# Graph network on one core: edge probabilities spread over the own-edge mask by four scalar operations instead of one broadcast product

## The edit

The one product of `pr`, spread over the four edges of a group, and the mask, spread over the 256 (group, head) pairs, is replaced by four operations, one for each edge of a group. Each takes the 256 probabilities, multiplies them by one column of the mask (a scalar for each partition), and writes every fourth element of `a_tok`. The values written are the same. Only the last of the four signals.

```diff
             def softmax(b, v):
                 ov = own_sc[:].rearrange("p (n e) -> p n e", e=EG)
                 av = a_tok[:].rearrange("p (n e) -> p n e", e=EG)
-                own = own_edge[:].unsqueeze(1).to_broadcast([P, G * H, EG])
                 dve.wait_ge(soft, 8 * b + 1)
...
                 dve.wait_ge(soft, 8 * b + 7)
 
-                nc.vector.tensor_tensor(av, pr[:].rearrange("p g h -> p (g h)").unsqueeze(2).to_broadcast([P, G * H, EG]),
-                                        own, ALU.mult).then_inc(soft, 1)
+                for e in range(EG):
+                    last = nc.vector.tensor_scalar(av[:, :, e], pr[:].rearrange("p g h -> p (g h)"),
+                                                   own_edge[:, e:e + 1], None, ALU.mult)
+                last.then_inc(soft, 1)
```

## The program it belongs to

```python
Q = (node_features @ Wq.T + bq).reshape(-1, 8, 32)      # K, V the same
scores = jnp.einsum('ehd,egd->ehg', Q[src], K[tgt]) * scale
attn = jax.nn.softmax(scores, axis=-1)
msg = jnp.einsum('ehg,egd->ehd', attn, V[tgt]).reshape(-1, 256)
msg = msg + edge_emb[edge_types]
out_e = msg @ Wo.T + bo
messages = jax.ops.segment_sum(out_e, src, num_segments=N_NODES)
...
x = x + messages            # first layer
x = x + L1_gnn(h, ...)      # second layer: relation products, segment sum, relu
```

## Baseline

| what | value |
|---|---|
| median of 3 runs | 3493.55 us (3488.05 to 3497.69) |
| the profiled execution's own time | 3495.38 us |
| its span in the profile | 3493.5 us |
| busy share of the span: PE, DVE, ACT, POOL | 81%, 83%, 77%, 74% |
| granted clock of TensorE, mean | 0.953 of full speed |
| changed operation (DVE, a_tok<-pr,own_edge), 98 of them | 1225 ns each, first start at 67.9 us, last at 1872.7 us |
| POOL gathers of the first edge stage, 784 of them | 816.9 us in all, 1042 ns each |
| POOL scatters of that stage, 196 + 196 of them | 324.6 + 324.3 us in all, 1656 and 1655 ns each |
| transfers by the DMA queue of the indirect DMAs | 26.2% of 16 engines' span |

### Its profile

One profiled execution on the slowest core, in us unless ns is written; L12 is line 12 of the kernel. 1 busy time (PEld: TensorE's weight loads), 2 busy tenths in 40 slices (PEclk: granted clock), 3 DMA queues, 4 the chain that ended last, 5 costly groups with the idle time before them and its releaser, 6 DMA issues. The chain is left out here.

```text
span 3493.5 us, 112179 instructions
## 1 busy us (share of the span) xinstructions
PE 2824.0 (81%) x41360; PEld 2036.2 (58%) x41360; DVE 2902.3 (83%) x7825; ACT 2680.0 (77%) x6427; POOL 2580.5 (74%) x2030
## 2 busy tenths in 40 slices
PE   3799989888988888888886687787777787776766
PEld 2677777777777777777775344344434444343665
DVE  5688888888888888888874688888888888886998
ACT  3688888888888888888884577777777777775776
POOL 7777777777777777777773678888888888886332
PEclk9899999999999999999997899999999999998788
DMA  7644444444444444444443333333333333333787
GB/s 262 182 85 84 84 85 85 86 86 83 85 84 84 84 84 85 83 82 85 82 81 53 76 41 41 41 41 41 40 41 41 41 41 40 41 41 44 261 296 269
DMA packets 356660, 311.77 MB, mean 89 GB/s; under 512 B 61884, under 2 KB 315601, under 8 KB 355896
## 3 DMA queue, kind: packets, MB, share of 16 engines
q0 software_dynamic: 150528, 128.58, 26.2%
q1 hardware_dynamic: 203054, 180.37, 17.1%
q10 hardware_dynamic: 2954, 1.61, 0.2%
HBM read 156.06 MB, written 128.47 MB: 81 GB/s over the span
## 5 line engine op out<-in xcount | busy, mean ns | idle before, releaser
L499 POOL DMA_INDIRECT hg<-in_x,gather_idx x784 | 816.9, 1042 | 238.9 <-issue 237.0
L1492 PE MATMUL psum<-w_rel,hTs 128*128 128x512 f32 x784 | 408.4, 646 | 143.4 <-DVE own_sc L952 106.9
L532 POOL DMA_INDIRECT hg<-x,g_idx x392 | 391.5, 999 | 129.7 <-issue 129.7
L1492 PE MATMUL psum<-w_rel,hTd 128*128 128x512 f32 x784 | 393.1, 625 | 111.2 <-DVE own_sc L952 84.6
L1132 ACT COPY k_blk<-psum 32x1024 f32<-32x1024 f32 x392 | 393.5, 1004 | 42.5 <-PE psum L1326 34.9
L1119 ACT COPY a_blk<-a_turned 32x1024 f32<-32x1024 f32 x392 | 408.9, 1043 | 9.5
L515 POOL DMA_INDIRECT x<-summed,s_rows x196 | 324.6, 1656 | 104.8 <-issue 51.9
L515 POOL DMA_INDIRECT x<-summed_b,s_rows x196 | 324.3, 1655 | 102.4 <-issue 47.9
L549 POOL DMA_INDIRECT agg<-summed,s_idx x196 | 315.6, 1610 | 77.9 <-issue 56.5
L549 POOL DMA_INDIRECT agg<-summed_b,s_idx_b x196 | 315.0, 1607 | 70.8 <-issue 59.4
L1492 PEld LDWEIGHTS psum<-w_rel,hTs 128*128 128x128 f32 x784 | 139.9, 198 | 332.3 <-DVE own_sc L952 147.2
(11 more groups left out here) (203 smaller groups left out, 7993.8 us busy)
## 6 DMA issues: line engine op xcount, KB each, us to landing
m_dense<-m_strip SPq DMA_DIRECT2D x1568, 32.0 KB
agg<-b_self SPq DMA_DIRECT2D x98, 256.0 KB
x<-in_x SPq DMA_DIRECT2D x20, 1250.0 KB
hg<-in_x,gather_idx POOLq DMA_INDIRECT x784
k_blk<-x SPq DMA_DIRECT2D x28, 448.0 KB, 3.7
a_blk<-x SPq DMA_DIRECT2D x28, 448.0 KB, 3.9
hg<-x,g_idx POOLq DMA_INDIRECT x392, 2.6
own_sc<-agg SPq DMA_DIRECT2D x14, 448.0 KB, 4.6
```

The source lines that it names most:

```text
L499: nc.gpsimd.indirect_dma_start(hg[:, 2 * J * v + s, :], None, x, bass.IndirectOffsetOnAxis(ap=gather_idx[:, b, s:s + 1], axis=0)).then_inc ...
L532: nc.gpsimd.indirect_dma_start(hg[:, J * q + j, :], None, x1, bass.IndirectOffsetOnAxis(ap=g_idx[:, J * q + j:J * q + j + 1], axis=0)).the ...
L1492: last = nc.tensor.matmul(y[:, 512 * a:512 * (a + 1)], r_T[u][:, P * j:P * (j + 1)], w_rel[:, 4 * a:4 * (a + 1), :].rearrange("p r o -> p ...
```

## Expected

GpSimd was taken to pace the first edge stage, filling its 18.6 us batches. From 3493.5 us, 3 us were added for VectorE and 5 us taken off for GpSimd: 3491.5 us, between 3474 and 3508.

## Measured

About level: a run takes 0.49% more time than it did.

| | before | with the change |
|---|---|---|
| median of 7 runs | 3493.79 us (3488.05 to 3497.69) | 3509.78 us (3500.90 to 3523.13) |
| ratio, with its 95% interval | | 1.0049 (1.0029 to 1.0068) |
| the profiled execution's own time | 3495.38 us | 3504.71 us |

The change made the kernel slower by 16 us. Timed a second time it was 3510.87 us against 3499.13 us, ratio 1.0033 (1.0013 to 1.0052).

A forecast was written before the change was run, and what follows sets the result against it.

The forecast's parts named there:

- no change: Whole kernel: the likeliest outcome, 3491.5 us against 3493.5 us before, with a chance of 0.48.
- the change acts only in the first edge stage: First edge stage, batches 18.6 us apart: the only place where the forecast let the change add or save time.
- VectorE's longer work: First edge stage: four scalar operations take 1.6 to 1.8 us, 0.4 to 0.6 us more a batch; 3 us counted, 11 at most.
- 5 us back from GpSimd: First edge stage: scatters return to their ordinary 1.61 us once the product is gone; 5 us counted of 16 possible.
- VectorE has room: First edge stage: VectorE sat idle before the queries in 54 of some 70 batches, 1.4 us at a time.
- GpSimd paces the stage, and a product of two SBUF operands holds it up: First edge stage: GpSimd fills all 18.6 us of a batch; a gather meeting such a product took 1.49 us against 1.04.
- a safe place: First edge stage: the changed product began inside a scatter, which took its ordinary 1.61 us, so it costs little there.

## Afterwards

### Why the prediction was wrong

**The outcome.** I forecast 3491.5 us with "no change" as the likeliest, and a range up to 3508. The change took 3509.78 us, 16 us more than before, just outside the range and clear of noise.

**The step that failed: "the change acts only in the first edge stage".** Its sum was 3 us for VectorE's longer work and 5 us back from GpSimd, both in that stage; that the change also displaces VectorE's program was a term that it didn't have. The change puts four instructions where one was in every unrolled batch, so the loops of both edge stages lie elsewhere in VectorE's program.

**The main cause: the displaced program of VectorE, which cost the old kernel as much without the change.** With the old product kept and 24 one-element memsets that run once ahead of the first stage, the kernel took 3514.1 us, ratio to before 1.0060 (1.0043 to 1.0077); with three one-element operations ahead of the product 3513.5 us; with one short reduction ahead of it 3511.5 us; before was 3499.1 to 3499.9 us beside them. None of these has the change, and each has its whole loss. (All three also add a small tile, which may move others in SBUF; the change has none, and no run has the tile alone.)

**Where the loss lies** is told in part by the traces. The second edge stage, none of whose operations was touched, took 8 us more in both pairs of traces (1304.3 against 1296.5 us, 1307.8 against 1299.6 us), and that is nearly all of the 9.3 and 7.0 us by which these profiled executions differ. In them the first edge stage ended within 1 us of before (1925.6 against 1926.5 us, 1912.2 against 1912.8 us). But the two traces of before differ by 13.7 us in this boundary, so this stage's length is not settled by such pairs. In the kernels with the product kept and something idle ahead of it the second stage took 4.8 to 7.7 us more and the first 7.5 to 11.6 us more than in before's second trace, though against its first trace, which took 1926.5 us to that point, none of them was later. The medians of the change and of before differ by 12 to 16 us; where the 4 to 8 us beyond the profiled executions lie no trace shows.

**Place alone is not enough.** In these runs the displaced program cost that much only where the operation also held GpSimd up. Four one-operand reductions at the place and in the number of the change took 3477.7 us, and one such reduction at the place of before 3474.2 us, so there the displacement and 0.9 us more of VectorE a batch cost 3.5 us together (both leave the mask out). Four products at the same place as the change gave the right results in 3484.9 us, 15 us under before.

**VectorE's longer work was the wrong size, and did little harm.** I took 1.6 to 1.8 us for the four operations, 0.4 to 0.6 us more a batch, from four scalar operations of 128 elements that took 1.21 us, by adding time for twice the elements. They took 1.31 us in the mean, 0.08 us more than the product: operations of 256 elements followed each other nearly as quickly as those of 128. The step after it held: I had said that VectorE has room, and the four reductions, 90 us more on VectorE in all than the one, cost at most those 3.5 us.

**"GpSimd paces the stage, and a product of two SBUF operands holds it up" was right, and more was to be had than I allowed.** I put at most 16 us on it, from the scatters' mean alone; the gathers, which the product held by 0.78 us when they began under it, stood in no term. With one one-operand reduction of the same length in place of the product (it leaves the mask out), GpSimd's gathers and scatters took 1435.3 us instead of 1465.8 and 1457.7 us, and the kernel 3474.2 us instead of 3499.1 us: 25 us.

**That scalar operations would give some of it back was the step that failed within the changed stage.** I counted 5 us, as if they held nothing up. They do, at another time. A scatter that had run for 0.7 to 0.9 us when the product began took its usual 1.61 us (21 cases); when the four scalar operations began there it took 0.60 us more (16 cases). I had read the first of these correctly and took it for a safe place; it was safe from the product only. In exchange, gathers that begin under the operation were held by 0.16 us instead of 0.78 us. Nothing came back: all gathers and scatters of the stage took 1470.8 and 1457.9 us with the change, 1465.8 and 1457.7 us before.

**What stays open.** How a displacement of VectorE's program costs time is shown in part. With the memsets and with the change VectorE stood idle 0.3 us once in every eight batches at a place where it never did before; the four displaced reductions had this too and were fast. In the second stage it tips the order of a VectorE product and a scatter that begin within 0.1 us of each other: the scatter takes 2.1 us if the product is first and 1.58 us if it isn't, and held scatters were 6 and 10 in the traces of before, 17 with the memsets, 10 and 24 with the change. But the one reduction had 24 of them without displacement, and in the first pair of traces all scatters together took only 1.6 of the 7.8 us. TensorE's granted clock in the second stage was lower as well, 0.940 and 0.941 with the change against 0.950 and 0.945 before, and 0.937 to 0.946 in all displaced programs; whether that is a cause or comes of the waiting was not tested. I haven't tried the change at a third place, nor shown what about the place matters.

### What to carry to other kernels

Where GpSimd issues indirect DMAs and paces a stage, ask of each VectorE operation beside it not how long it is but when it holds GpSimd up: here one-operand reductions never did, the product of two SBUF operands held what began under it, and the scalar operations what was under way. Before a difference of half a per cent is put down to an edit, time the old kernel with its program displaced by a few idle instructions, and compare the stages that the edit doesn't touch, in two traces of each kernel at least. A product split in four was worth more here than the faster scalar operations.

### What the runs showed of the hardware that was not expected

- 24 one-element memsets that run once, with the small tile that they write, made a kernel of 3500 us slower by 14 us (ratio 1.0060, 1.0043 to 1.0077).
- One product of 1,024 elements took 1.23 us, four of 256 took 2.14 to 2.16 us, and the kernel with four was the faster by 15 us.
- A scalar operation from SBUF to SBUF took 0.753 us for 1,024 elements, but four of 256 in a row took about 1.3 us. The four also write every fourth element, which the one doesn't; no run tells the two apart.
- An order of two instructions that differs by hundredths of a microsecond went with over 0.5 us of a scatter.
